# Two layers of attention on one core: VectorE instead of GpSimd normalises the probabilities

## The edit

The multiplication leaves GpSimd's program and stands in VectorE's, right behind the reciprocal of the same slot, after a wait for that reciprocal. The buffer, the operands and the semaphore that TensorE waits for stay the same.

```diff
@@ GpSimd's loop over the slots
                     split_rest(s, cols, r_lo_ready)
-
-                pool.wait_ge(inv_ready, n + 1)
-                pr = probs[n % PBUFS]
-                nc.gpsimd.tensor_scalar(pr[:], pr[:], inv_sum[:, n:n + 1], None, ALU.mult).then_inc(probs_ready, 1)
                 if n in values_at:
@@ VectorE's loop over the slots
                 if n < SLOTS:
                     dve.wait_ge(exp_ready, n + 1)
                     nc.vector.reciprocal(inv_sum[:, n:n + 1], row_sum[:, n:n + 1]).then_inc(inv_ready, 1)
+                    pr = probs[n % PBUFS]
+                    dve.wait_ge(inv_ready, n + 1)
+                    nc.vector.tensor_scalar(pr[:], pr[:], inv_sum[:, n:n + 1], None, ALU.mult).then_inc(probs_ready, 1)
                 for use, u in uses(n, 1):
                     read_aux(use, u)
```

## The computation

```python
# layer 0, per image
q, k, v = x @ wq + bq, x @ wk + bk, x @ wv + bv
attn = softmax((q @ k.T) * 128 ** -0.5, axis=-1)     # 1024 x 1024
x = (attn @ v) @ wp + bp + x
# layer 1, per image
h = group_norm(x, gamma, beta)                        # 32 groups of 4 channels
q, v, k = split(h @ w_qkv + b_qkv, 3)
attn = softmax(scale * (q @ k.T), axis=-1)
out = (attn @ v) @ w_out + b_out + x
```

## Where the time went without the edit

| What | Value |
| --- | --- |
| median of 3 runs | 301.8 us (301.45 to 303.03) |
| profiled execution, its own time | 302.41 us |
| span of its trace | 300.6 us |
| TensorE busy (PE) | 285.2 us, 95% |
| VectorE busy (DVE) | 236.7 us, 79% |
| GpSimd busy (POOL) | 215.8 us, 72% |
| ScalarE busy (ACT) | 190.4 us, 63% |
| granted TensorE clock | 1.00 of full speed in all of the span |
| chain that ended last | PE 75%, DVE 13%, POOL 6%, ACT 3% of the span |

### Profiler output for the unedited kernel

One profiled execution on the slowest core, in us unless ns is written; L12 is line 12 of the kernel. 1 busy time (PEld: TensorE's weight loads), 2 busy tenths in 40 slices (PEclk: granted clock), 3 DMA queues, 4 the chain that ended last, 5 costly groups with the idle time before them and its releaser, 6 DMA issues.

```text
span 300.6 us, 4365 instructions
## 1 busy us (share of the span) xinstructions
PE 285.2 (95%) x1582; PEld 239.4 (80%) x1582; DVE 236.7 (79%) x411; ACT 190.4 (63%) x348; POOL 215.8 (72%) x99
## 2 busy tenths in 40 slices
PE   4968899999999998998999999899999999999995
PEld 3657788888888887885888888778888888888885
DVE  3658878787877899999877889999878687886642
ACT  3678676867857766555656765556657656766551
POOL 5399989797998879495685877647665766577730
PEclk9999999999999999999999999999999999999999
DMA  6100201010000000000000000001010101001012
GB/s 183 27 0 2 70 2 37 0 35 0 2 1 2 0 0 3 1 0 2 0 0 2 0 0 2 0 1 38 0 35 2 35 0 37 0 0 37 0 37 70
DMA packets 10708, 5.00 MB, mean 17 GB/s; under 512 B 1728, under 2 KB 10688, under 8 KB 10688
## 3 DMA queue, kind: packets, MB, share of 16 engines
q1 hardware_dynamic: 10480, 4.66, 5.6%
q10 hardware_dynamic: 144, 0.07, 0.1%
q0 software_dynamic: 64, 0.00, 0.0%
HBM read 2.63 MB, written 2.10 MB: 16 GB/s over the span
## 4 chain that ended last, share of the span: by engine, by line
PE 75%; DVE 13%; POOL 6%; ACT 3%; DMA 1%; issue 1%; ACTq 0%; DVEq 0%
PE y L815 24%; PE scores L775 23%; PE pT L790 14%; PE aux L752 6%; POOL probs L387 5%; DVE neg_max L654 3%; DVE pT_lo L667 2%; ACT probs L470 2%; PE aux L733 2%; PE aux L729 2%; PE aux L697 1%; DVE rstd L501 1%; DMA x_in<-in_x_dram 1%; PE scores L815 1%; POOL r_lo L371 1%; DVE wv_n L581 1%
## 5 line engine op out<-in xcount | busy, mean ns | idle before, releaser
L387 POOL TENSOR_SCALAR probs<-probs,inv_sum 128x1024 f32<-128x1024 f32 x64 | 182.5, 2854 | 70.0 <-DVE inv_sum L672 69.9
L654 DVE TENSOR_REDUCE neg_max<-scores 128x1 f32<-128x1024 f32 x64 | 78.0, 1218 | 22.6 <-PE scores L775 22.3
L667 DVE TENSOR_TENSOR pT_lo<-pT,pT_hi 128x512 fp32r<-128x512 f32 x128 | 81.8, 680 | 9.3 <-ACT pT_hi L464 9.3
L464 ACT ACTIVATE pT_hi<-pT 128x512 fp32r<-128x512 f32 x128 | 69.2, 595 | 18.7 <-PE pT L790 18.7
L470 ACT ACTIVATE probs<-scores,neg_max 128x1024 f32<-128x1024 f32 x64 | 71.9, 1124 | 9.3 <-DVE neg_max L654 9.2
L790 PE MATMUL pT<-ident,probs 128*128 128x128 f32 x512 | 66.7, 273 | 4.2 <-POOL probs L387 4.2
L790 PEld LDWEIGHTS pT<-ident,probs 128*128 128x128 f32 x512 | 59.0, 141 | 11.0 <-POOL probs L387 5.6
L815 PE MATMUL y<-pT_hi,v_hi 128*128 128x512 f32 (+1 forms) x128 | 54.6, 427 | 2.1 <-DVE r_lo L592 1.1
L775 PE MATMUL scores<-k_hi,q_hi 128*128 128x512 f32 x128 | 51.3, 401 | 0.1
L775 PE MATMUL scores<-k_lo,q_hi 128*128 128x512 f32 x128 | 50.4, 394 | 0.0
L775 PE MATMUL scores<-k_hi,q_lo 128*128 128x512 f32 x128 | 49.9, 390 | 0.0
(11 more groups left out here) (147 smaller groups left out, 292.3 us busy)
## 6 DMA issues: line engine op xcount, KB each, us to landing
x_in<-in_x_dram SPq DMA_DIRECT2D x8, 256.0 KB, 2.9
out_dram<-o_tok SPq DMA_DIRECT2D x7, 256.0 KB, 2.3
out_dram<-o_tok SPq DMA_DIRECT2D x2, 128.0 KB, 1.8
w_in<-in_L_conv_w_qkv_dram SPq DMA_DIRECT2D x1, 192.0 KB, 3.1
w_in<-in_L_conv_wq_dram ACTq DMA_DIRECT2D x1, 64.0 KB, 2.8
w_in<-in_L_conv_wk_dram SPq DMA_DIRECT2D x1, 64.0 KB, 3.5
w_in<-in_L_conv_wv_dram SPq DMA_DIRECT2D x1, 64.0 KB, 3.0
w_in<-in_L_conv_wp_dram SPq DMA_DIRECT2D x1, 64.0 KB, 2.7
```

The lines of the kernel that those rows point to most:

```text
L387: nc.gpsimd.tensor_scalar(pr[:], pr[:], inv_sum[:, n:n + 1], None, ALU.mult).then_inc(probs_ready, 1)
L464: nc.scalar.activation(pT_hi[g % 2][:, PER * half:PER * (half + 1), P * q:P * (q + 1)], pT[half][:], ACT.Copy).then_inc(pT_hi_ready[half], 1)
L654: nc.vector.tensor_reduce(neg_max[:, n:n + 1], scores[n % 2][:], AX.X, ALU.max, negate=True).then_inc(max_ready, 1)
L667: nc.vector.tensor_tensor(pT_lo[g % 2][:, rows, cols], pT[half][:], pT_hi[g % 2][:, rows, cols].bitcast(F32), ALU.subtract).then_inc(pT_lo ...
```

## Measured

Change in run time: +2.7%.

The kernel takes 310.19 us (309.88 to 310.78) against 301.87 us before: the ratio is 1.0272, with a 95% interval from 1.024 to 1.0304. It is slower by about 8.3 us. The span of the profiled execution, which itself took 309.88 us, grew from 300.6 to 308.1 us.

The account below looks back on a forecast made before the run. TensorE was taken to bound the kernel (busy 285.2 of 300.6 us), GpSimd only early, between 15 and 22.5 us. Sum: 301.8 - 4.2 - 0.5 + 2 = 299.1 us, range 296 to 304.5 us.

Parts of the forecast that it names:

- The price of a product: On VectorE, one 1024-column multiplication was to cost 0.73 us, estimated from two small multiplications by a column.
- The relief from GpSimd, minus 4.2 and minus 0.5 us: TensorE's transposes no longer wait for GpSimd's product, minus 4.2 us; the shorter group-norm chain gives minus 0.5 us.
- Delayed maxima and low parts in VectorE's fuller slots, plus 2: On the path, VectorE's added work of about 0.8 us per slot delays row maxima and low parts, costing 2 us.
- The early gap in TensorE's work: Between 15 and 22.5 us GpSimd was said to bound the kernel, busy without a gap while TensorE works 4.99 us.
- the wrong full stretch: Group norm, 180 to 210 us: VectorE busy 28.9 of 30 us; five more do not fit, but perhaps 4 come back.
- with that gone: In the group norm, VectorE's long instructions were put down to GpSimd's product; without it perhaps 4 us come back.
- The way to slower that was named: VectorE takes 1.22 us per product, 78 us for 64, becomes the bound at 315 or 306 us busy; about 310 us.

## Review

### Why the prediction was wrong

The prediction was 299.1 us, faster, with a range up to 304.5 us; the kernel took 310.19 us, slower by 2.7%. The main cause: the product entered the chain row maximum, exponential, reciprocal, row maximum on VectorE and ScalarE, and this chain, or VectorE's program alone, paces the kernel in the early slots and in slots 16 to 31 (a slot is the work on one of the 64 tiles of scores; slots 16 to 31 are the second half of layer 0). With no product on any engine the kernel takes 294.6 us, with it on GpSimd 302.5, with it on VectorE 310.7 (the last by its ratio). Multiplying only half of each tile gave back 7.4 of the 8.2 us lost, so the length of the product on this path is what costs; this gain and those named below overlap and do not add up.

- **The price of a product, right.** Forecast 0.73 us from two small multiplications by a column, at 0.52 ns for each further element; measured 0.754 us. (The two durations, 0.203 and 0.266 us, themselves give 0.50 ns and 0.71 us.) This tile does not run at the speed of the row maximum, 1.218 us for the same 1024 elements out of PSUM. The Trainium skill, page "VectorE: DVE Perf Modes", section "Mode 2×_2P — use both read ports for one tensor", says that a float32 `tensor_scalar` on a tensor in SBUF makes two results a cycle, and that PSUM rules this mode out. The trace agrees as far as the two compare: 512 columns more took 0.267 us, 0.52 ns each, while the row maximum took up to 1.19 ns an element.
- **The relief from GpSimd, minus 4.2 and minus 0.5 us, too small.** Leaving the product out altogether gave minus 7.9 us, 3.5 of it by slot 6. The prediction took the waits of 4.2 us that the trace put down to GpSimd's product for its whole cost on the path; they were about half of it.
- **"Delayed maxima and low parts in VectorE's fuller slots, plus 2": the step that failed.** This term is what the product costs on VectorE. It measured 16 us (310.7 against 294.6 without a product), eight times as much. Three things were missed. First, early on the product took GpSimd's place on the path instead of leaving it: 0.75 us of a chain of 3.36 us per slot, in place of up to 4.07 us set by GpSimd before. The early gap in TensorE's work was read as GpSimd's doing alone, and the next limit behind it was not looked for. Putting the product behind the next row maximum, into the time in which VectorE waits for the exponential, brought the kernel to 305.9 us.
- Second, **the wrong full stretch was priced.** The prediction looked at 180 to 210 us, where VectorE had been busy for 28.9 of 30 us, and said that it nearly pays for itself. It did: the 32 products of layer 1 as a whole cost under 1 us against the kernel before. But the second half of layer 0 (75 to 150 us) was also nearly full, 66.8 of 75 us, and its 16 products need about 12 us. With VectorE multiplying only in these 16 slots the kernel took 307.7 us; with GpSimd keeping just these, 304.7 us, against 302.5 us before.
- Third, **"with that gone" was half true.** The prediction expected VectorE's long instructions in the group norm to become short once GpSimd's product is gone. It put them down to that product, which holds for eleven of the twelve in the kernel before, and the group norm's two-element steps did become short (0.162 us in all six cases). But the 1.005 us multiplication that the prediction cited had met a subtraction, GpSimd's 22 subtractions remain, and five VectorE instructions, two of them the new products, still met one and took 5.0 us more. Narrowing the subtractions to 8 elements removed these and brought 305.9 us. The Trainium skill, page "SBUF — State Buffer", section "Who interferes with whom", says that VectorE in a mode that uses both of its SBUF ports and GpSimd block each other for a whole instruction, whichever issues first. The trace agrees for the subtractions: a 0.28 us multiplication that began 0.36 us into a 1.60 us subtraction took 1.32 us and ended just behind it. It does not for GpSimd's product, which held VectorE up only in about the first 1.1 of its 2.85 us. These hits alone are not the cause of the loss: before the change seven, 5.5 us, fell into the second half of layer 0 and TensorE still worked 72.6 of 75 us there, and with GpSimd keeping the products of these slots there were again seven, 5.5 us, and no loss there against the kernel before. What the hits cost before the change was not tried.
- **The way to slower that was named** ended at about 310 us, the time that was measured, from products of 1.22 us, which did not occur: they took 0.754 us. The agreement of the number is chance. That VectorE would set the pace came true, but at 274 us busy, not 306, since it need not be full over the whole run but only in a stretch.

What stays open: how much of the loss is left with the product behind the next row maximum and the subtractions narrowed at once, which was not tried; and how much of the 5.0 us that narrowing gave back comes from subtractions that finish earlier.

### What to carry to other kernels

Before moving work onto an engine, read its busy time by stretch and not over the span, and price every full stretch; an engine at 79% of the span was at 89% in the 75 us that decided here. Where a wait on one engine falls away, follow the loop that would set the pace next, slot by slot, with the new instruction in it; and put such an instruction where the engine already waits, not right behind the instruction that feeds it, which here was worth 4.9 of some 8.2 us.

### What the runs showed of the hardware

Leaving out a product that ran on GpSimd gave back 7.9 us although TensorE waited only 4.2 us for it: 3.6 us by slot 16, 1.8 us more by slot 32 and 2.0 us more by slot 54. The two later parts fall where the group norm runs, and there GpSimd's product had stretched VectorE's instructions (1.06 us in place of 0.27). That this is their cause was not separated.

GpSimd's product held VectorE up for less than its own length. One of GpSimd's products in the kernel before, and VectorE's instructions that began during it (start us, us, what):

```profile
122.41 2.85 POOL L387 TENSOR_SCALAR probs<-probs,inv_sum 128x1024 f32<-128x1024 f32 x1 [1.60 <-DVE inv_sum L672]
122.63 0.90 DVE L501 SCALAR_TENSOR_TENSOR rstd<-newton,rstd 128x2 f32<-128x2 f32 x1
123.57 0.23 DVE L505 TENSOR_SCALAR gn_a<-rstd,gn_affine 128x2 f32<-128x2 f32 x1
123.83 0.16 DVE L507 TENSOR_TENSOR gn_ma<-gmean,gn_a 128x2 f32<-128x2 f32 x1
```

The first VectorE step took 0.90 us in place of 0.16 and ended 1.1 us after the product's start; the next ones had their usual length, though the product ran for another 1.7 us by its record.

With the product behind the next row maximum, TensorE's granted clock fell for a while in the profiled execution. Windows of that kernel (length, busy us of PE, PEld, DVE, ACT and POOL, clock):

```profile
130.00:133.00 3.00, 1.13 (x6) 0.63 (x5) 3.00 (x9) 1.18 (x2) 0.00 (x0) 1.00 0.00 0
133.00:137.00 4.00, 4.00 (x15) 3.44 (x16) 4.00 (x11) 2.55 (x5) 0.00 (x0) 0.58 0.00 0
```

TensorE was busy for 1.13 of 3 us, as it waited 1.9 us for a group-norm vector from VectorE (vb), and then worked four microseconds at 0.58 of full speed on average, mostly at 0.50, which is 1.2 GHz. The profiled execution of the kernel after had no such dip, although TensorE waited 2.1 us for the same vector there. The dip does not explain the time: this execution, with a mean granted clock of 0.994, was the shortest of that kernel's four, 305.1 us; the others had 0.998 to 1.0 and took 305.6 to 306.2 us.
